# Reordering TensorE's slots in a fused attention kernel: side work ahead of the lagging weighted sum

### What does this kernel compute?

```python
def _L0_xattn_ref(latents, context, ...):          # (32, 64, 128), (32, 1601, 128)
    lat = layernorm(latents, ln_l_w, ln_l_b)
    ctx = layernorm(context, ln_c_w, ln_c_b)
    q = (lat @ Wq).reshape(b, n, H, D).transpose(0, 2, 1, 3)      # H = 16, D = 64
    k, v = jnp.split(ctx @ Wkv, 2, axis=-1)
    ...
    attn = jnp.einsum('bhnd,bhsd->bhns', q, k) * scale
    attn = jax.nn.softmax(jnp.clip(attn, -11.0, 11.0), axis=-1)
    out = jnp.einsum('bhns,bhsd->bhnd', attn, v)
    ...
    return out @ Wo + bo

x = x + _L0_xattn_ref(_layernorm(x), ctx_1024, ...)
x = x + _L0_attn_ref(_layernorm(x), ...)           # rotary, causal, 16 heads on 4 kv heads
x = x + _L0_ffn_ref(_layernorm(x), ...)            # top-1 of 8 experts, gelu
```

### Which lines change?

In every pair but the first, the weighted sum moves from ahead of all side work of its slot to behind it. No instruction is added or taken away; only TensorE's order changes, while the order on ScalarE, VectorE and GpSimd stays.

```diff
+SIDE_FIRST = range(26)
...
+                def weigh_lagging(it, i):
+                    if i < LAG and it.front:
+                        weigh(it.p - 1, STEPS - LAG + i)
+                    if i >= LAG and it.tiles:
+                        weigh(it.p, i - LAG)
+
                 def iteration(it):
...
                     for i in range(STEPS):
                         if it.tiles:
                             scores(it, i)
-                        if i < LAG and it.front:
-                            weigh(r, STEPS - LAG + i)
-                        if i >= LAG and it.tiles:
-                            weigh(p, i - LAG)
+                        if i not in SIDE_FIRST or it.first:
+                            weigh_lagging(it, i)
                         if it.back:
                             back(it, i, s)
                         if it.front:
...
                             last.then_inc(filled, 1)
+                        if i in SIDE_FIRST and not it.first:
+                            weigh_lagging(it, i)
```

### What did one profiled run look like?

The page is one execution under the profiler, slowest core; times in us unless marked ns, Lnnn a source line. Parts: engine busy times, 40 slices in busy tenths (PEclk is TensorE's granted clock), DMA queues, the critical chain, the costliest instruction groups (busy, mean ns, idle before and its releaser), DMA issues.

```text
span 1594.3 us, 22904 instructions
## 1 busy us (share of the span) xinstructions
PE 1552.9 (97%) x7926; PEld 1264.1 (79%) x7926; DVE 1368.9 (86%) x2589; ACT 1147.5 (72%) x1482; POOL 701.4 (44%) x708
## 2 busy tenths in 40 slices
PE   7999999999999999999999999999999999999996
PEld 6877888887878878877888888878788787878875
DVE  6888988979889798897989989798897988978785
ACT  5676787777777777777767877777777767777663
POOL 4544533455433555434445334544345444344212
PEclk9999999999999999999999999999999999999998
DMA  3111110011110011110111000111100101100000
GB/s 127 58 38 35 38 35 16 25 37 38 35 40 16 21 38 35 39 35 2 38 37 38 35 24 17 37 38 35 39 27 11 38 35 40 35 3 16 17 1 4
DMA packets 21109, 50.72 MB, mean 32 GB/s; under 512 B 4185, under 2 KB 12674, under 8 KB 20610
## 3 DMA queue, kind: packets, MB, share of 16 engines
q1 hardware_dynamic: 20994, 49.25, 9.4%
HBM read 47.95 MB, written 1.17 MB: 31 GB/s over the span
## 4 chain that ended last, share of the span: by engine, by line
PE 75%; DVE 12%; ACT 8%; issue 5%; DMA 0%; POOL 0%; POOLq 0%; ACTq 0%; DVEq 0%
PE out_ps L1366 27%; PE score_ps L1366 27%; DVE p_lo L981 5%; PE bank_a L1561 4%; ACT p_hi L776 3%; PE bank_b L1442 2%; PE bank_a L1630 2%; PE bank_b L1550 2%; DVE q_lo L1032 1%; DVE expo L1236 1%; ACT L899 1%; ACT L839 1%; ACT q_hi L845 1%; DVE att_sum L1039 1%; PE bank_a L1569 1%
## 5 line engine op out<-in xcount | busy, mean ns | idle before, releaser
L899 ACT ACTIVATE expo<-score_ps 128x1024 f32<-128x1024 f32 (+1 forms) x416 | 427.9, 1029 | 261.7 <-PE score_ps L1366 258.8
L981 DVE TENSOR_TENSOR p_lo<-expo,p_hi 128x1024 fp32r<-128x1024 f32 (+1 forms) x416 | 547.9, 1317 | 16.9 <-ACT p_hi L776 16.1
L776 ACT CAST p_hi<-expo 128x1024 fp32r<-128x1024 f32 (+1 forms) x416 | 434.3, 1044 | 47.8 <-DVE expo L1236 35.7
L1236 DVE TENSOR_SCALAR expo<-expo 128x1024 f32<-128x1024 f32 (+1 forms) x416 | 332.9, 800 | 91.1 <-ACT expo L899 91.0
L289 POOL TENSOR_SCALAR ctx<-ctx,neg_mean,rstd 128x127 f32<-128x127 f32 (+1 forms) x416 | 330.5, 808 | 3.7
L1366 PE MATMUL score_ps<-q_hi,xt_hi 128*128 128x512 f32 x830 | 295.4, 437 | 0.0
L1366 PE MATMUL out_ps<-p_hi,xh_hi 128*128 128x512 f32 (+1 forms) x832 | 263.7, 398 | 14.2 <-DVE p_lo L981 9.8
L1366 PE MATMUL score_ps<-q_lo,xt_hi 128*128 128x512 f32 x830 | 259.4, 394 | 0.0
L1366 PE MATMUL out_ps<-p_lo,xh_hi 128*128 128x512 f32 (+1 forms) x832 | 258.1, 391 | 0.0
L1366 PE MATMUL score_ps<-q_hi,xt_lo 128*128 128x512 f32 x830 | 258.0, 392 | 0.0
L1366 PE MATMUL out_ps<-p_hi,xh_lo 128*128 128x512 f32 (+1 forms) x832 | 257.2, 390 | 0.0
(11 more groups left out here) (331 smaller groups left out, 1871.2 us busy)
## 6 DMA issues: line engine op xcount, KB each, us to landing
ctx<-in_ctx SPq DMA_DIRECT2D x32, 768.0 KB
shared<-recip_row SPq DMA_DIRECT2D x30, 512.0 KB, 3.6
kept_sb<-in_kept SPq DMA_DIRECT2D x1, 1412.0 KB, 5.9
shared<-in_project SPq DMA_DIRECT2D x1, 1090.0 KB, 5.1
ctx<-in_ctx SPq DMA_DIRECT2D x32, 32.5 KB
xq<-in_x SPq DMA_DIRECT2D x16, 64.0 KB, 4.4
kept_sb<-in_values SPq DMA_DIRECT2D x1, 1024.0 KB, 9.0
res<-in_x SPq DMA_DIRECT2D x16, 64.0 KB, 4.1
```

Source lines behind the costliest of these rows:

```text
L776: nc.scalar.copy(p_hi[i % P_BUFFERS][0:m, :], e_buffer(parity, i)[0:m, :]).then_inc(p_hi_ready, 1)
L899: nc.scalar.activation(e_buffer(it.parity, i)[0:m, :], score_ps[i % 2][0:m, :], ACT.Exp).then_inc(exp_ready, 1)
L981: nc.vector.tensor_tensor(p_lo[k][0:m, :], e_buffer(parity, i)[0:m, :], p_hi[k][0:m, :].bitcast(f32), ALU.subtract).then_inc(p_lo_ready, 1)
L1236: nc.vector.tensor_scalar(e, e, float(np.exp(-CLIP)), float(np.exp(CLIP)), ALU.max, ALU.min).then_inc(clipped, 1)
```

### What were the times without the change?

| what | value |
|---|---|
| time, median of 3 runs | 1594.57 us (1593.91 to 1597.84) |
| the profiled execution's own time, and its span | 1596.07 us, 1594.3 us |
| busy: TensorE, VectorE, ScalarE, GpSimd | 97%, 86%, 72%, 44% |
| granted TensorE clock, mean | 0.996 |
| chain of waits, whole span: TensorE, VectorE, ScalarE, issue | 75%, 12%, 8%, 5% |
| TensorE idle ahead of the first pass of the weighted sum, whole span | 14.2 us |
| six matmuls of a tile's scores, of its weighted sum, on the chain in slot 10 of one pair | 1.40 us, 1.37 us |

### What was predicted before the run?

TensorE, 97% busy, was taken to bound the kernel. Losses of about 3, 1.4 and 1.6 us made 6 us a pair, 84 us in 14 pairs: 1680 us, lowered for overlap to 1668 us, range 1628 to 1696.

### Faster or slower?

The edit cost 7.9% of the run time.

The changed kernel takes 1721.14 us (median of 4 runs, 1719.66 to 1726.25), the kernel before 1594.24 us in the same comparison: 1.0793 times as long, with a 95% interval of 1.0775 to 1.0811, or 127 us more. The time lies above the range.

What follows compares the result with a forecast made beforehand.

Steps and rivals of the forecast that it cites:

- late banks: Where emptying a bank hangs on the slot's own scores or sum, TensorE waits: 6 us a pair.
- Slot 3: TensorE waits for bank_b in slot 3: 2.1 us lost, about 3 with a late bank in slots 2 and 6.
- Slot 10: In slot 10, side work comes at the sum's old place, before VectorE's q_lo ends: 1.4 us more.
- Slots 16 to 0: Later out_ps copy and slot 18's transposes waiting for the rotary result: 2.4 us, less 0.8 of old waits, 1.6.
- The sum: Losses of slots 3, 10 and 16 to 0 together: 6 us a pair, 84 us in 14 pairs, 1680 us.
- such losses partly overlap: A stalled TensorE lets the other engines catch up, so 1668 us is taken instead of 1680.
- The other side: Lagging sums gain slack, no bank is late, 14.2 us of TensorE idle vanish: 1580 us; faster by over 0.3%: chance 0.10.

### Why the prediction missed: the banks were late as forecast, the clock was left out

**The main cause.** The forecast was 1668 us (1628 to 1696), 74 us more than before, from banks emptied late; measured were 127 us more. Each of the 26 slots in which TensorE works a pair of elements had its lagging weighted sum, 1.4 us of ready work, between the scores and the side work; during it VectorE and ScalarE emptied the PSUM bank (`bank_a` or `bank_b`) that the side work wants. With the sum behind the side work, TensorE stands still in four places of every pair with all stages: 2.5 us in slot 3 (35.4 us in 14 pairs), 2.1 in slot 18 (30.8 in 15), 1.9 in slot 10 (24.7 in 13), 1.3 in slot 16 (18.3 in 14), by the waits of its weight loads. These waits, with smaller ones in slots 2, 5 and 6, make about 94 of the 127 us: with the waits of slots 3 and 18 filled by throwaway matmuls the clock stayed at 0.996 and the kernel took 1687.9 us against 1594.0. With the old order back in six slots around the four places (2, 3, 10, 15, 16, 18) it took 1616.3 us, so these slots carry 105 of the 127 us, clock included. The other 33 us are the clock: after most of the waits of slots 3 and 18 TensorE was granted half of it for some us (0.51 from 849.1 to 852.6 us), and in this time one weighted sum took 2.5 us on the chain of waits instead of 1.4.

**Point by point.**

- That the change removes nothing and that late banks would cost: right. The waits named for slots 3, 10, 16 and 18 are the four largest in the profile after.
- Slot 3, put at 2.1 us, about 3 with slots 2 and 6: the copy of the sum's bank out_ps, the cast, the subtraction that makes p_lo and the copy of bank_b took 3.4 us from the end of the sum (845.66 to 849.05 us), and TensorE's matmuls stood for 2.10 us. With slots 2, 5 and 6 it came to 3.9 us a pair, counted by weight loads (2.5, 0.7 and 0.7): somewhat over the 3. With side work first in slots 2 and 3 alone the kernel took 1629.7 us, 2.5 us a pair more than before, so this loss stands by itself.
- Slot 10, whose bank is free only when VectorE's q_lo has read it, put at 1.4 us more: 1.9 us of weight-load wait against 0.6 before, 1.3 more. Right.
- Slots 16 to 0, put at 2.4 us of late copy and late rotary result less 0.8 of old waits, 1.6 net: by weight loads 3.8 us (1.3, 2.1 and 0.4 in slots 16 and 18) less about 2.4 of old waits that vanished (1.6 for p_lo, 0.6 and 0.3 in slots 16 and 18), 1.4 net; by the idle ahead of the matmuls 2.7 less 0.7, 2.0 net. The size was right. That it holds by weight loads, the count that adds up to the 6.6 us of the next point, is luck: there both terms were some 1.5 us larger than put, and these cancel.
- The sum, 6 us a pair or 84 us, and then the discount to 1668 us because "such losses partly overlap": wrong. A pair in which the clock stays up takes 103.2 us against 96.6, 6.6 us more, so the terms were to be added in full. If anything overlapped, it was losses that had not been counted: with the old order back in those six slots, waits in slots 5, 6, 22 and 0 were larger than in the changed kernel or new, and the kernel stayed 22 us above the kernel before. That TensorE's standing still had hidden them is likely, not shown.
- The step that failed: the sum took every matmul at the speed of the kernel before. That kernel ran at a mean clock of 0.996; with the new waits it was 0.972, and with the waits of slots 3 and 18 filled 0.996 again. This term, put at nothing without a reason, measured 33 us. With it, 84 and 33 make 1711 us; the waits at the 94 us that they cost make 1721.
- The other side, that the weighted sums, coming later in their slots, would no longer wait and bring 1580 us: the first half of it happened. The sums' wait for p_lo fell from 26.6 to 2.6 us. It was paid for several times over by banks that were late.

### What carries over to other kernels?

Before moving work on an engine that runs in order, ask what it was hiding: ready work between two uses of a buffer is the time in which others empty it, and moving it ahead or behind turns its length into a wait wherever the emptying ends just in time. If TensorE begins to pause where it did not, price the slower clock as well, as a range, since equal waits here had it behind them or not; a wait that can't be removed can be filled with throwaway matmuls, which here cost nothing and gave back 33 us. And when a wait is gone, look for the next user of the same engine behind it: with VectorE full, a copy done earlier moved a wait from slot 3 to slots 5 and 6 and took none away.

### What did the runs show of the hardware that was not expected?

The clock does not fall after every wait of a given length. The same 2.10 us in slot 3 is followed by half-speed matmuls in 12 of 14 pairs of the changed kernel, in 1 of 14 when only slots 2 and 3 are changed, and in none of the waits of slot 10 (1.48 us) in the changed kernel. What is left in these traces is the moment at which a wait comes: with only slots 2 and 3 changed, eleven pairs alike to 0.04 us kept full clock behind this wait, and the twelfth, alike up to the end of the wait, did not. Filling the wait of slot 10, with those of slots 3 and 18 left as they were, cut the slow stretches from 25 to 13 and the time by 10.9 us; there, too, successive pairs with the same waits had two slow stretches, one and none. Emptying bank_b earlier in slot 3, which put waits of 1.48 and 0.38 us in slots 5 and 6 in place of the 2.10 us, cut them to 5, all behind the wait of slot 18, which was nearly as before (about 1.66 against 1.64 us), with about as much waiting in all. Whether TensorE's load counts beside the moment stays open, since both runs changed both. So a change in one slot can alter the clock in another, and extra matmuls can make a kernel faster.
